# A sparse-attention and mixture-of-experts kernel: row weights finished before the scatter, gate inputs transposed by DMA, loops written out

## The edit

- Gate weights: in attention ScalarE writes the exponentials to a small tile of its own, GpSimd adds, takes the power -1 and multiplies, and puts the finished weight of each expert (twice) behind the row before it scatters it. In the expert stage SyncE fetches only the block's own expert's weight (8 bytes a row) and VectorE's three operations are gone.
- Gate inputs: two DMA transposes a block on SyncE's queue, from the rows in SBUF, in place of 8 TensorE transposes and ScalarE's copy from PSUM.
- Loops of VectorE, ScalarE, GpSimd and SyncE are written out, and SyncE's list follows the steps.
- The final addition: the lower expert's rows are gathered without adding, then the attention output is added by a plain accumulating DMA, then the higher expert's rows are added.

```diff
 # attention
-            def tokens_transposed(b, r):           # PE
-                pe.wait_ge(s_rhi, b + 1)
-                pe.wait_ge(s_rlo, b + 1)
...
-                            last = pe.transpose(dst[:, at:at + P], rows[:, r, q, h * D + c * P:h * D + (c + 1) * P],
-                                                ident16[:, :])
...
-                    act.activation(xn2_t[:, :, :, :, :].rearrange("p h q c k -> p (h q c k)"), ps_a.bitcast(fp16),
-                                   ACT.Copy).then_inc(s_xn2_t, 1)
...
+                if g == 6:                          # SP
+                    sp.wait_ge(s_rhi, b - 1)
+                    sp.wait_ge(s_rlo, b - 1)
+                    if alive(b - 3):
+                        sp.wait_ge(s_logit_ps, b - 2)
+                    for q in range(QT):
+                        sp.dma_start_transpose(xn2_t[:, q, :, :], rows[:, r, q, 0:ROW]).then_inc(s_xn2_t, 16)
...
             def scatter(b, r):                      # POOL
+                pool.wait_ge(s_ex, b + 1)
+                pool.tensor_scalar(ex_sum[:, 0, :], ex[:, :, E + 1:E + 2].rearrange("p q k -> p (q k)"), 1.0, 1.0,
+                                   ALU.add, ALU.mult).then_inc(s_ex_sum, 1)
+                pool.wait_ge(s_ex_sum, b * 2 + 1)
+                pool.tensor_tensor(ex_sum[:, 1, :], ex_sum[:, 0, :], inverse[:, :], ALU.pow).then_inc(s_ex_sum, 1)
...
+                    last = pool.tensor_scalar(rows[:, r, q, ROW:FULL].bitcast(fp32).rearrange("p (e k) -> p e k", k=2),
+                                              ex[:, q, 0:E, None].to_broadcast([P, E, 2]),
+                                              ex_sum[:, 1, q:q + 1], Y_INV, ALU.mult, ALU.mult)
...
-                    act.activation(extra[:, 0:E], logits[:, q, :], ACT.Exp, bias=less_max[:, q:q + 1])
-                    last = act.activation(extra[:, E:2 * E], top[:, q, :], ACT.Exp, bias=less_max[:, q:q + 1])
+                    act.activation(ex[:, q, 0:E], logits[:, q, :], ACT.Exp, bias=less_max[:, q:q + 1])
+                    last = act.activation(ex[:, q, E:E + TOP], top[:, q, 0:TOP], ACT.Exp, bias=less_max[:, q:q + 1])
 # both stages
-            with eng.Fori(PEELED, PASSES - 1) as it:
+            for it in range(PASSES):
...
 # experts
-                sp.dma_start(x_extra[:, n, :, :].bitcast(u32), extra).then_inc(s_xe[n], 16)
+                if b >= BU:
+                    sp.wait_ge(s_y, b - BU + 1)
+                sp.dma_start(y_scale[:, n, :, :].bitcast(u32), own).then_inc(s_scale_in[n], 16)
...
-            def row_weights(b, n, it):              # DVE
-                dve.wait_ge(s_xe[n % BU], (it + n // BU) * 16 + 16)
...
-                e = dve.value_load(eid[0:1, bass.ds(b, 1)], min_val=0, max_val=E - 1)
...
-                dve.tensor_scalar(gate_sum[:, 0, :], extra[:, :, E + 1:E + 2].rearrange("p q k -> p (q k)"), 1.0, None,
-                                  ALU.add).then_inc(s_gate_sum, 1)
...
-                dve.reciprocal(gate_sum[:, 1, :], gate_sum[:, 0, :]).then_inc(s_gate_sum, 1)
...
-                dve.scalar_tensor_tensor(y_scale[:, n % BU, :], ...
...
-                    if hc == AHEAD - 1:
-                        row_weights(b, n, it)
...
             for i in range(PARTS):                  # POOL
-                if i + 1 < PARTS:
-                    own_rows(i + 1)
-                add_rows(i, 0)
+                low_rows(i)
+                if i >= 1:
+                    add_own(i - 1)
+            add_own(PARTS - 1)
             for i in range(PARTS):
-                add_rows(i, 1)
+                add_high(i)
```

More of the change, by code:

```diff
@@ L20 @@
 EXTRA = 32
+W_SCALE = 2.0 ** 8
+H_SCALE = 2.0 ** -5
+Y_INV = 1.0 / (W_SCALE * W_SCALE * H_SCALE)
 TB = 256
@@ L81, in attention @@
     PASSES = STEPS // SLOTS
-    PEELED = 2
     SUB_LAG = GROUPS + 2
@@ L95, in attention @@
     assert KT == 4 and QT == 2
-    FILLED, COUNTED, CONSTANTS = 7, 12, 18
+    FILLED, COUNTED, CONSTANTS = 8, 13, 19
     GATE_SCALE = 2.0 ** 8
@@ L150, in attention @@
         xn2 = sb("xn2", [P, QT, D], fp32)
-        xn2_t = sb("xn2_t", [P, 2, QT, DC, P], fp16)
+        xn2_t = sb("xn2_t", [P, QT, 2 * DC, P], fp16)
         rows = sb("rows", [P, 2, QT, FULL], fp16)
@@ L165, in attention @@
         less_max = sb("less_max", [P, QT], fp32)
+        ex = sb("ex", [P, QT, E + TOP], fp32)
+        ex_sum = sb("ex_sum", [P, 2, QT], fp32)
+        inverse = sb("inverse", [P, QT], fp32)
         next_row = sb("next_row", [P, E], fp32)
@@ L271, in attention @@
         s_rlo = sem("s_rlo")
-        s_xn2_ps = sem("s_xn2_ps")
         s_xn2_t = sem("s_xn2_t")
@@ L285, in attention @@
         s_ex = sem("s_ex")
+        s_ex_sum = sem("s_ex_sum")
+        s_weights = sem("s_weights")
         s_pad = sem("s_pad")
@@ L300, in passes @@
         def passes(eng, step):
-            for it in range(PEELED):
+            for it in range(PASSES):
                 for n in range(SLOTS):
                     step(n, it)
-            with eng.Fori(PEELED, PASSES - 1) as it:
[L307 to L310, removed]
             for n in range(DRAIN):
@@ L349, in _ @@
                              .to_broadcast([P, ys_d.shape[0] // P // FILLS, D])).then_inc(s_fill, 16)
[L351 to L382, removed]
+            def step(n, it):
+                at, b, g = where(n, it)
+                if n >= GROUPS and it + 1 < PASSES:
+                    sp.wait_ge(s_mask, at + 1)
+                    sp.dma_start(adj_sb[:, g, :, :], adj_t[:, g, :, (it + 1) * 2 * QB:(it + 2) * 2 * QB]
+                                 ).then_inc(s_adj[g], 16)
+                if not alive(b - 2):
+                    return
+                r, done = b % 2, (b - 2) * QT
+                if g == 4:
+                    sp.wait_ge(s_x1, b - 1)
+                    sp.dma_start(x1_t[:, done:done + QT, :], x_io[:, r, :, :]).then_inc(s_x1_out[r], 16)
+                if g == 5 and alive(b):
+                    sp.wait_ge(s_xn2, b - 1)
+                    sp.wait_ge(s_x1_out[r], b // 2 * 16)
+                    sp.dma_start(x_io[:, r, :, :], x_t[:, b * QT:(b + 1) * QT, :]).then_inc(s_xin[r], 16)
+                if g == 6:
[5 more added lines that the diff above has]
+                        sp.dma_start_transpose(xn2_t[:, q, :, :], rows[:, r, q, 0:ROW]).then_inc(s_xn2_t, 16)
@@ L383, in _, with first_weights @@
+            def first_weights():
+                sp.wait_ge(s_mask, STEPS)
+                sp.wait_ge(s_mrow_ps, BLOCKS)
+                for i in range(3):
+                    load_piece(sp, weights, stage, i, s_first_w)
+            for it in range(PASSES):
+                for n in range(SLOTS):
+                    step(n, it)
+            for n in range(DRAIN):
+                if n == 2:
+                    first_weights()
+                step(n, PASSES)
             sp.wait_ge(s_const, FILLED)
@@ L401, in _ @@
             pool.memset(zero[:, :], 0.0).then_inc(s_const, 1)
+            pool.memset(inverse[:, :], -1.0).then_inc(s_const, 1)
             pool.wait_ge(s_const, FILLED)
@@ L457, in scatter @@
             def scatter(b, r):
+                pool.wait_ge(s_ex, b + 1)
[3 more added lines that the diff above has]
+                pool.tensor_tensor(ex_sum[:, 1, :], ex_sum[:, 0, :], inverse[:, :], ALU.pow).then_inc(s_ex_sum, 1)
+                pool.wait_ge(s_ex_sum, b * 2 + 2)
+                if b >= 2:
+                    pool.wait_ge(s_scatter[r], 16 * TOP * QT * (b // 2))
+                for q in range(QT):
+                    last = pool.tensor_scalar(rows[:, r, q, ROW:FULL].bitcast(fp32).rearrange("p (e k) -> p e k", k=2),
+                                              ex[:, q, 0:E, None].to_broadcast([P, E, 2]),
+                                              ex_sum[:, 1, q:q + 1], Y_INV, ALU.mult, ALU.mult)
+                last.then_inc(s_weights, 1)
+                pool.wait_ge(s_weights, b + 1)
                 pool.wait_ge(s_const, CONSTANTS)
@@ L462, in scatter @@
                 pool.wait_ge(s_rlo, b + 1)
-                pool.wait_ge(s_ex, b + 1)
                 for q in range(QT):
@@ L476, in pair @@
                         scatter(b - 1, (r + 1) % 2)
-            pair(0)
-            with pool.Fori(1, BLOCKS // 2) as it:
+            for it in range(BLOCKS // 2 + 1):
                 pair(it)
-            pair(BLOCKS // 2)
             for r in range(2):
@@ L590, in values_product @@
                 last.then_inc(s_pv, 1)
-            def tokens_transposed(b, r):
-                pe.wait_ge(s_rhi, b + 1)
-                pe.wait_ge(s_rlo, b + 1)
[L596 to L602, removed]
-                            last = pe.transpose(dst[:, at:at + P], rows[:, r, q, h * D + c * P:h * D + (c + 1) * P],
-                                                ident16[:, :])
-                last.then_inc(s_xn2_ps, 1)
             def gate(b):
@@ L610, in gate @@
                     pe.wait_ge(s_glo, 1)
-                pe.wait_ge(s_xn2_t, b + 1)
```

(101 more changed lines are left out.)

## The computation

```python
q, k, v = n @ Wq.T, n @ Wk.T, n @ Wv.T              # n = layernorm(x)
scores = jnp.where(adj.T, q @ k.T, -1e30)
x = x + jnp.where(adj.T, softmax(scores, axis=1), 0) @ v
f = layernorm(x)
weights, indices = top_k(f @ gate_w.T, 2); weights = softmax(weights)
for e in range(8):
    y = (silu(f @ w1[e].T) * (f @ w3[e].T)) @ w2[e].T
    out = out + combine[:, e:e + 1] * y             # combine: weights at indices, 0 elsewhere
x = x + out
```

## Where the time went without the edit

| | before |
|---|---|
| median time | 1343.78 us |
| profiled execution, its own time | 1343.77 us |
| its span | 1342.0 us |
| PE busy | 1239.9 us (92%) |
| DVE busy | 966.3 us (72%) |
| ACT busy | 690.8 us (51%) |
| POOL busy | 421.1 us (31%) |
| DMA moved | 110.12 MB, 82 GB/s over the span |

### Profiler output for the unedited kernel

The page is one execution under the profiler, slowest core; times in us unless marked ns, Lnnn a source line. Parts: engine busy times, 40 slices in busy tenths (PEclk is TensorE's granted clock), DMA queues, the critical chain, the costliest instruction groups (busy, mean ns, idle before and its releaser), DMA issues. The chain is left out here.

```text
span 1342.0 us, 31964 instructions
## 1 busy us (share of the span) xinstructions
PE 1239.9 (92%) x11308; PEld 1081.2 (81%) x11308; DVE 966.3 (72%) x1810; ACT 690.8 (51%) x1114; POOL 421.1 (31%) x302
## 2 busy tenths in 40 slices
PE   2899999999999999999999972889889999999997
PEld 1788888888888888888888761777778888888886
DVE  5889999999999999999999973444544443443443
ACT  2746666666666666666666642333334333343343
POOL 3500002220222022202220345899950000007886
PEclk9999999999999999999999995999999999999999
DMA  9601003111030030120300314545422212128887
GB/s 319 215 26 39 17 9 89 33 55 50 26 96 34 9 88 33 35 70 26 96 30 5 104 39 143 155 148 148 145 58 49 50 42 48 43 50 157 168 164 171
DMA packets 145052, 110.12 MB, mean 82 GB/s; under 512 B 57312, under 2 KB 138208, under 8 KB 144928
## 3 DMA queue, kind: packets, MB, share of 16 engines
q1 hardware_dynamic: 116320, 58.92, 16.4%
q0 software_dynamic: 16912, 38.02, 11.4%
q10 hardware_dynamic: 11696, 11.34, 2.5%
HBM read 58.06 MB, written 39.98 MB: 73 GB/s over the span
## 5 line engine op out<-in xcount | busy, mean ns | idle before, releaser
L1289 PE MATMUL ps_ab<-xs_both,w_hi 128*128 128x256 f16 x1872 | 326.1, 276 | 22.6 <-DVEq L1396 22.6
L585 PE MATMUL ps_out<-val_hi,p_hi 128*128 128x257 f16 x1024 | 281.9, 275 | 4.9 <-DVE x_io L869 4.1
L1401 DVE SCALAR_TENSOR_TENSOR ps_ab<-act_a,ps_ab 128x256 f32<-128x256 f32 x234 | 100.1, 428 | 257.4 <-ACT act_a L1359 257.2
L585 PE MATMUL ps_out<-val_hi,p_lo 128*128 128x257 f16 x1024 | 279.7, 273 | 0.0
L558 PE MATMUL ps_scores<-qT_hi,kT_lo 128*128 128x256 f16 x1024 | 279.1, 273 | 0.0
L558 PE MATMUL ps_scores<-qT_lo,kT_hi 128*128 128x256 f16 x1024 | 279.0, 272 | 0.0
L558 PE MATMUL ps_scores<-qT_hi,kT_hi 128*128 128x256 f16 x1024 | 279.0, 272 | 0.0
L585 PE MATMUL ps_out<-val_lo,p_hi 128*128 128x256 f16 x1024 | 278.3, 272 | 0.0
L1289 PE MATMUL ps_ab<-xs_both,w_lo 128*128 128x256 f16 x936 | 258.4, 276 | 0.0
L1359 ACT ACTIVATE act_a<-ps_ab 128x256 f32<-128x256 f32 x234 | 89.9, 384 | 306.9 <-PE ps_ab L1289 306.9
L759 ACT ACTIVATE e_sb<-t_sb,scales 128x1024 f32<-128x1024 f32 x128 | 147.2, 1150 | 154.9 <-DVE t_sb L1004 154.9
(11 more groups left out here) (181 smaller groups left out, 2059.7 us busy)
## 6 DMA issues: line engine op xcount, KB each, us to landing
stage<-in_adj SPq DMA_DIRECT2D x64, 256.0 KB, 5.3
stage<-in_w_t POOLq DMA_DIRECT2D x21, 768.0 KB, 5.0
ys_d<-zero SPq DMA_DIRECT2D x6, 1664.0 KB, 14.3
ys_d<-y_sb ACTq DMA_DIRECT2D x39, 256.0 KB
t_sb<-in_x SPq DMA_DIRECT2D x8, 512.0 KB, 7.9
x_io<-in_x SPq DMA_DIRECT2D x16, 256.0 KB, 3.0
x_d<-x_io SPq DMA_DIRECT2D x16, 256.0 KB, 2.2
w_lo<-x_d POOLq DMA_DIRECT2D x8, 512.0 KB, 5.6
```

The costliest lines, as they stand in the source:

```text
L585: last = pe.matmul(ps_o[q][:, 0:width], (p_hi, p_lo)[a][:, slot, s * QB + q * P:s * QB + (q + 1) * P], val[w][:, kt, 0:width], start=(g == ...
L1289: last = pe.matmul(ps_ab[hc % BU][:, i, :], w_all[w][:, bass.ds(e, 1), i, at:at + P].rearrange("p e n -> p (e n)"), xs_t[a][:, n % BU, c, ...
L1401: dve.scalar_tensor_tensor(hid[hc % BU], act_a[:, hc % BU, :], H_SCALE, ps_ab[hc % BU][:, 1, :], ALU.mult, ALU.mult).then_inc(s_hid, 1)
```

## On the chip

New time over old: 0.9734, so faster.

The changed kernel took 1307.93 us (median of 4 runs, 1304.21 to 1310.23) beside 1343.66 us for the kernel before on the same chip: ratio 0.9734, 95% interval 0.971 to 0.9757. That is 35.7 us faster. The profiled execution has a span of 1306.4 us.

A forecast was written before the change was run, and what follows sets the result against it. TensorE was taken to bound attention, and VectorE to hold TensorE up in the expert stage. From 1344 us, gains of 7, 27 and 8 and a cost of 4 gave 1306, set at 1308 us, range 1296 to 1326.

The forecast's parts named there:

- The stall of VectorE: Expert stage while GpSimd splits weights: VectorE holds up TensorE; removing the row weights from VectorE returns all 27 us.
- The late blocks of the expert stage: Expert stage's later blocks: little lost to VectorE's row weights; at most 17 us open, half taken, 8 us gain.
- open remainder: Later expert stage: at most 5% of the remaining 335 us, 17 us, of which half, 8 us, was taken.
- Attention's transposes: Attention, bound by TensorE: dropping eight TensorE transposes saves 0.45 us a block, about 7 us over 16 blocks.
- The drain between the stages: Between attention and expert stage: two exposed DMA transposes, behind GpSimd's new operations, replace transposes and copy; 4 us cost.
- The final addition: Kernel's end: the final gather's cheaper first half should keep GpSimd off the end; no size given.
- The rival: Attention: slow or waiting DMA transposes stall TensorE some 5 us in each of 16 blocks, near 1382 us; chance of slower 0.05.
- The sum: Whole kernel: 1344 - 7 - 27 - 8 + 4 = 1306 us, set at 1308 us.

## Looking back

### Why the prediction came close, and where a step missed

**What made the kernel faster.** The main cause is that the expert stage's row weights are no longer computed on VectorE, where two of the three tiny operations, in the blocks that run while GpSimd splits weights, waited for GpSimd's operation to end, with the hidden tile and then TensorE behind them. Put back alone into the changed kernel, the three operations made it 23.3 us slower (1331.27 against 1307.93 us), and TensorE's matmuls between 840 and 1000 us fell from 1445 to 1187. With the first operand of the addition and of the product in PSUM instead, the three took about 0.16 us each and the kernel 1305.16 us. Part of the loss came through TensorE's clock: with the operations put back its granted clock in that stretch was 0.96, without them, and with the operand in PSUM, 1.00. The second cause is the written-out loops: alone, in the kernel before, they gave 8.2 us. Added up that is 31.5 of 35.7 us, but the two were not undone together and may overlap: the loops alone also raised the count between 840 and 1000 us from 1185 to 1212. What the 8-byte fetch and the new order of SyncE's list bring was not measured alone.

On this the Trainium skill, page "SBUF — State Buffer", section "Who interferes with whom", says that VectorE shares a pair of SBUF ports with GpSimd under an exclusive lock held for the whole instruction; that `tensor_scalar` can enter the modes that take the pair, and that an operation with two SBUF inputs contends with GpSimd's reads, while one with a single SBUF input outside those modes does not. The traces agree: the addition (a `tensor_scalar`, up to 3.07 us) and the product with two SBUF inputs (up to 2.93 us) waited, the reciprocal took 165 to 166 ns in all 39 blocks, and with an operand in PSUM none waited.

**The stall of VectorE (27 us forecast).** Read from the matmul counts of two windows and from one tiny operation that lasted 3.10 us, it was right in place and nearly in size: 28.5 us by the counts of the two profiles, which hold some 3 us of the loops, and 23.3 us by the run that puts the operations back. The forecast compared stretches with and without GpSimd's work, but did not say why an addition takes 3.10 us; that it waits for GpSimd is shown by the ends that coincide and by the run with the operand in PSUM. It gave the clock no term; the clock's share of the loss, at most some 6 us (an estimate from granted clocks of 0.96 and 1.00 over 160 us), lies inside the counts.

**The late blocks of the expert stage (8 us forecast).** Over the stretch of the forecast, from 1000 us to the end, the size was too large: 44 more matmuls between 1000 and 1200 us are 4.8 us, and behind 1200 us nothing was gained (about 0.114 us a matmul before, 0.115 after). The step that failed is that the written-out loops were given nothing. The forecast said of attention that they act off the path and give nothing, and in the expert stage it gave them no term. In attention the sentence holds: outputs leave every 45.09 us before (151.17 to 737.33 us) and every 45.04 us with only the loops written out. In the expert stage it does not: written-out loops alone brought the window from 1000 to 1200 us from 1780 to 1820 matmuls and the kernel to 1335.6 us, with the row weights still on VectorE. The forecast counted this gain once, as half of an open remainder without a cause.

**Attention's transposes (7 us forecast).** The mechanism holds, the size was too large: 0.32 us a block in place of 0.45, some 5 us, and less of it is seen at the end: from the first to the last start of attention's products with the values the changed kernel took 686.7 us, with TensorE's transposes put back 688.8. In the changed kernel's profile TensorE stood still for 1.88 us up to 754.33 us and then ran at 1.2 GHz for a while (granted clock 0.83 from 750 to 760 us, 57 matmuls); with the transposes put back the clock stayed at 1.00 there (83). Of the four profiled kernels with the changed attention stage three show this loss of clock (the one without it, that with the row weights' operand in PSUM, took 684.4 us), of the three with TensorE's transposes none; whether the change brings it is not settled.

**The drain between the stages (4 us of cost forecast).** It grew by 3.0 us, from 33.9 to 36.9 us. With TensorE's transposes put back it was 35.5 us, so about half of the growth belongs to the DMA transposes; the rest does not come from the loops alone (34.0 us in the kernel before with its loops written out) and was not split further. Gain in attention and cost in the drain nearly cancel: the kernel with TensorE's transposes put back took 1309.97 us, which can't be told from 1307.93.

**The final addition.** The forecast that the cheaper first half keeps GpSimd off the end came true, with the end 3.8 us behind the last matmul (6.4 before). No gain in time can be told: with the old order the kernel took 1308.25 us, and in the profiles the new order costs TensorE 2.4 us more between 1200 and 1250 us.

**The rival** that DMA transposes from SBUF would stall TensorE in each block did not occur: TensorE is busy for all of 400 to 720 us, and the only wait that a DMA transpose ended is the one in the drain, for the last block, whose rows became ready 4.5 us before it ended.

**The sum.** That 1308 us met 1307.93 is in part luck: the gains of attention and of the late blocks were taken too large, while the end, which comes 3.8 us behind the last matmul where it came 6.4 us behind, had no term, and the drain cost 3.0 us in place of 4.

### What to carry to other kernels

An operation on a few elements that lasts microseconds may be a wait, as here: look at which engine ends an operation at the same instant. Work that is due on an engine in the critical chain belongs to an earlier stage, or into a form or memory that does not meet the other engine's work. Before crediting a stage's gain to one cause, read its stretches apart: here the stretch with GpSimd busy gained mostly by the waits that are gone, the stretch with GpSimd idle by the loops. And where a profile names what ended a wait, look whether that was done long before.

### What was not expected of the hardware

The wait may go both ways. Near the end of attention GpSimd's two new small products took 8.36 us together (one of them up to 6.03 us, 0.28 us at the median of 32), while VectorE ran operations with two SBUF inputs nearly back to back. The timelines of GpSimd and VectorE in the kernel after:

```profile
777.87 8.36 POOL L477 TENSOR_SCALAR rows<-ex,ex_sum 128x16 f32<-128x16 f32 x2
```

```profile
777.40 1.22 DVE L1000 TENSOR_TENSOR t_sb<-t_sb,m_row 128x1024 f32<-128x1024 f32 x1
778.54 1.22 DVE L1009 TENSOR_TENSOR p_lo<-e_sb,p_hi 128x1024 f16<-128x1024 f32 x1
779.67 0.68 DVE L893 TENSOR_TENSOR rows<-xn,rows 128x512 f16<-128x512 f32 x1
780.27 1.22 DVE L1000 TENSOR_TENSOR t_sb<-t_sb,m_row 128x1024 f32<-128x1024 f32 x1
```

No run isolates this direction. It delays the scatters of the last block but one, which were issued by 792.8 us, still well ahead of the last block's at 810.1.

Loops cost where the chain is tight. Steps of the expert stage, counted by ScalarE's first operation in each, come every 1.96 to 1.97 us when nothing disturbs them; in the kernel before in most late blocks three of the six came after 2.2 to 2.3, 1.7 and 2.2 to 2.4 us, and with the loops written out nearly all after 1.96 to 2.15 us. TensorE itself lost time in one step of the six, the one in which it loads the next block's expert number into a register: 2.24 to 2.42 us before, 2.00 to 2.14 with the loops written out, though its own list is the same in both. Why was not tested.
